# A graph-attention layer: x loaded through another queue, some small steps and one group of transposes moved

## The diff under test

The next batch's x (one DMA of 512 KB and four of 128 KB) is issued by ScalarE in step 2, after its leaky ReLU, and no longer by SyncE. ScalarE copies the f1 rows out of `side_ps` in step 9 instead of step 10; the stores to DRAM stay in step 10. VectorE sums f1 in step 9 instead of step 10. The four bias additions on GpSimd go from two in step 15 and one in each of the next batch's steps 0 and 1 to one in each of steps 14 and 15 and two in step 0. TensorE transposes the fourth chunk of an A block after the first instead of after the second matmul chunk of its step. Quarter loads and stores go in the order 0, 2, 1, 3.

```diff
-    SUM_STEPS = [10, 14]
+    SUM_STEPS = [9, 14]
     ROWS_STEP = 9
+    COPY_ROWS_STEP = 9
     STORE_F1_STEP = 10
-    ADD_STEP = 15
+    ADD_STEPS = [14, 15]

+        def load_x(eng, b):
+
+            wait(eng, xn_done, BLOCKS * (b - 1))
+            wait(eng, x_added, CHUNKS * (b - 1))
+            eng.dma_start(x_in[:, b % 2, 0:A_BLOCKS, :], a_rows(x[b])).then_inc(x_landed[b % 2], 16)
+            for q in (0, 2, 1, 3):
+                eng.dma_start(x_in[quad(q), b % 2, A_BLOCKS:, :], b_rows(x[b], q)).then_inc(x_landed[b % 2], 16)

 # SyncE
             def store_out(b):
...
-                for q in range(QUADS):
+                for q in (0, 2, 1, 3):
...
-            load_x(0)
+            load_x(sp, 0)
...
-                if n == LOAD_X_STEP and b + 1 < B:
-                    load_x(b + 1)

 # GpSimd
-                if n == ADD_STEP:
-                    add_bias(b, 0)
-                    add_bias(b, 1)
-                if n < 2 and b > 0:
-                    add_bias(b - 1, 2 + n)
+                if n in ADD_STEPS:
+                    add_bias(b, ADD_STEPS.index(n))
+                if n == 0 and b > 0:
+                    add_bias(b - 1, 2)
+                    add_bias(b - 1, 3)

 # ScalarE
-            def store_f1(b):
+            def copy_rows(b):
                 act.wait_ge(rows_made, b)
                 act.copy(f_rows[:], side_ps[0:BLOCKS, 0:P]).then_inc(rows_copied, 1)
+
+            def store_f1(b):
                 act.wait_ge(rows_copied, b)
...
+                if n == LOAD_X_STEP and b + 1 < B:
+                    load_x(act, b + 1)
+                if n == COPY_ROWS_STEP and b + 1 < B:
+                    copy_rows(b + 1)
                 if n == STORE_F1_STEP and b + 1 < B:
                     store_f1(b + 1)

 # TensorE
-                if k < TOTAL and IS_A[k]:
-                    todo = [None, (k, AT_BANKS), (k + 1, 0), (k + 1, 1), (k + 1, 2)]
-                else:
-                    todo = [(k + 1, 0), (k + 1, 1), (k + 1, 2)]
-                for c in range(max(CHUNKS, len(todo))):
-                    if j >= 0 and c < CHUNKS:
+                todo = [(k, AT_BANKS)] if k < TOTAL and IS_A[k] else []
+                if k + 1 < TOTAL and IS_A[k + 1]:
+                    todo += [(k + 1, c) for c in range(AT_BANKS)]
+                for c in range(CHUNKS):
+                    if j >= 0:
                         multiply_chunk(j, c)
-                    if c < len(todo) and todo[c] and todo[c][0] < TOTAL and IS_A[todo[c][0]]:
+                    if c < len(todo):
                         transpose_chunk(*todo[c])
```

More of the change, by code:

```diff
@@ L234, in load_b @@
                                      ).then_inc(b_landed[slot], 16)
[L236 to L240, removed]
-                for q in range(QUADS):
-                    sp.dma_start(x_in[quad(q), b % 2, A_BLOCKS:, :], b_rows(x[b], q)).then_inc(x_landed[b % 2], 16)
             def load_bias():
```

## The computation

```python
h = einsum('bnf,fo->bno', x, W)
f1 = h @ a1
f2 = h @ a2
e = f1 + swapaxes(f2, 1, 2)
e = where(e >= 0, e, 0.2 * e)
attention = softmax(adj * e, axis=1)
out = einsum('bij,bjo->bio', attention, h) + bias + x
```

## Where the time went without the edit

| | |
|---|---|
| median of three executions | 702.21 us (701.88 to 704.32) |
| the profiled execution | 706.48 us, span 704.7 us |
| mean granted TensorE clock in it | 0.961 |
| TensorE matmul busy | 624.8 us (89%) |
| VectorE busy | 538.9 us (76%) |
| ScalarE busy | 528.4 us (75%) |
| GpSimd busy | 295.2 us (42%) |
| DMA traffic | 160.09 MB, mean 227 GB/s |

### One profiled run, no edit

One profiled execution on the slowest core, in us unless ns is written; L12 is line 12 of the kernel. 1 busy time (PEld: TensorE's weight loads), 2 busy tenths in 40 slices (PEclk: granted clock), 3 DMA queues, 4 the chain that ended last, 5 costly groups with the idle time before them and its releaser, 6 DMA issues.

```text
span 704.7 us, 8231 instructions
## 1 busy us (share of the span) xinstructions
PE 624.8 (89%) x2332; PEld 337.4 (48%) x2332; DVE 538.9 (76%) x1264; ACT 528.4 (75%) x429; POOL 295.2 (42%) x390
## 2 busy tenths in 40 slices
PE   4879786997999889979899989999799987999997
PEld 3544333554545444545445545555444544455544
DVE  3638894886788958886588976888778885888883
ACT  3938786877599758985489875997769976798881
POOL 0008842077331944246442475317733185330003
PEclk9979998998999999999899999999999998999999
DMA  9999999998799968999389996999979996897022
GB/s 258 263 290 251 288 252 239 263 256 213 238 223 293 229 192 261 240 277 251 108 262 260 262 250 201 236 270 247 242 239 210 291 241 157 266 228 222 1 60 60
DMA packets 244982, 160.09 MB, mean 227 GB/s; under 512 B 12432, under 2 KB 244040, under 8 KB 244040
## 3 DMA queue, kind: packets, MB, share of 16 engines
q1 hardware_dynamic: 242960, 151.89, 87.2%
q10 hardware_dynamic: 1976, 7.66, 3.1%
HBM read 151.06 MB, written 8.45 MB: 226 GB/s over the span
## 4 chain that ended last, share of the span: by engine, by line
PE 27%; issue 25%; POOL 16%; DVE 11%; SPq 10%; DMA 7%; ACT 5%; POOLq 0%; DVEq 0%; ACTq 0%
PE yT_ps L526 20%; DVE block L435 7%; DMA x_in<-in_x_dram 6%; PE at_ps L516 5%; SPq L242 4%; POOL xn L331 4%; POOL products L306 3%; POOL out_sb L324 3%; SPq L232 3%; ACT block L404 2%; POOL products L313 2%; POOL products L310 2%; ACT block L358 2%; DVE sq_t L445 2%; POOL folded L317 2%
## 5 line engine op out<-in xcount | busy, mean ns | idle before, releaser
L526 PE MATMUL yT_ps<-block,xn 128*128 128x512 f32 x1024 | 508.4, 613 | 26.8 <-POOL xn L331 25.4
L404 ACT ACTIVATE block<-block,neg_max 128x2048 f32<-128x2048 f32 x128 | 256.2, 2002 | 149.1 <-DVE neg_max L491 149.1
L435 DVE CUSTOM_DVE_ANT_0 block<-at_ps,block 128x512 f32<-128x512 f32 x256 | 170.3, 689 | 133.8 <-PE at_ps L516 122.1
L358 ACT ACTIVATE block<-f_all,f_new 128x2048 f32<-128x2048 f32 x128 | 254.9, 1992 | 1.7 <-DVE f_new L473 1.7
L526 PEld LDWEIGHTS yT_ps<-block,xn 128*128 128x128 f32 x1024 | 172.6, 195 | 155.1 <-issue 80.1
L331 POOL TENSOR_TENSOR xn<-x_in,z_inv 128x128 f32<-128x128 f32 x128 | 52.2, 408 | 365.4 <-DVE z_inv L451 365.4
L516 PEld LDWEIGHTS at_ps<-ident,adj_a 128*128 128x128 f32 x1024 | 134.2, 147 | 146.7 <-issue 131.6
L516 PE MATMUL at_ps<-ident,adj_a 128*128 128x128 f32 x1024 | 159.9, 283 | 10.1 <-DMA adj_a<-in_adj_dram 7.1
L435 DVE CUSTOM_DVE_ANT_0 block<-sq_t,block 128x1024 f32<-128x1024 f32 x128 | 165.8, 1329 | 0.0
L445 DVE STREAM_TRANSPOSE sq_t<-adj_b 128x1024 f32<-128x1024 f32 x128 | 150.5, 1214 | 6.8 <-DMA adj_b<-in_adj_dram 6.6
L306 POOL TENSOR_TENSOR products<-x_in,wa_rows 128x512 f32<-128x512 f32 x56 | 75.4, 1347 | 20.7 <-DMA x_in<-in_x_dram 20.7
(11 more groups left out here) (28 smaller groups left out, 59.8 us busy)
## 6 DMA issues: line engine op xcount, KB each, us to landing
adj_a<-in_adj_dram SPq DMA_DIRECT2D x128, 512.0 KB, 7.1
adj_b<-in_adj_dram SPq DMA_DIRECT2D x512, 128.0 KB, 3.8
f_all<-f_dram ACTq DMA_DIRECT2D x7, 1024.0 KB, 4.9
x_in<-in_x_dram SPq DMA_DIRECT2D x8, 512.0 KB, 8.3
x_in<-in_x_dram SPq DMA_DIRECT2D x32, 128.0 KB, 6.1
out_dram<-out_sb SPq DMA_DIRECT2D x7, 512.0 KB, 3.4
out_dram<-out_sb SPq DMA_DIRECT2D x28, 128.0 KB, 3.1
bias_sb<-in_L_gnn_bias_dram SPq DMA_DIRECT2D x1, 512.0 KB, 5.8
```

Source lines behind the costliest of these rows:

```text
L358: act.activation(block[:, k % BLOCK_BUFS, :], f1_all[:, b % 2, :], ACT.Prelu, bias=f_new[:, b % 2, 1, slot:slot + 1], scale=1.0, alpha=SLO ...
L404: act.activation(E, E, ACT.Exp, bias=neg_max[:, k % 4:k % 4 + 1], scale=1.0, accum_out=z_sum[:, k % 4:k % 4 + 1]).then_inc(exp_done, 1)
L435: dve.tensor_tensor_reduce(rows, at, rows, 1.0, NEG_BIG, ALU.mult, ALU.max, part_max[:, k % 4, part:part + 1]).then_inc(s_done, 1)
L526: pe.matmul(yT_ps[:, c, :], xn[:, k % (LAG + 1), :], block[:, k % BLOCK_BUFS, cols(c)], start=(n == 0), stop=(n == BLOCKS - 1)).then_inc(m ...
```

## On the chip

The edit saved 8.2% of the run time.

The kernel after the change takes 647.01 us (642.84 to 647.89, four runs) against 703.27 us before: ratio 0.9176, 95% interval 0.9113 to 0.9239. The prediction was 675 us, with a range of 663 to 690: right in direction, and half of the gain was missed.

A forecast was written before the change was run, and what follows sets the result against it. TensorE was taken to bound the main loop, matmuls filling 89% of the span. Terms 21 + 9 + 2 + 4 - 7 = 29 us less gave 673 us; 675 was forecast, range 663 to 690.

The forecast's parts named there:

- The rows: Step 10: TensorE's wait for the bank holding the f1 rows goes when ScalarE copies them in step 9; 21 us.
- the clock behind the wait: Behind step 10's wait, two matmul instructions run at a lower clock; about 1.5 us less per batch, 9 us together.
- The wait for x: GpSimd's first product with x: x lands sooner, GpSimd loses less of 3.10 us; some 4 us of 25.4 go.
- a queue of its own: The reason given for x's 4 us: on its own queue x should land sooner than through SyncE.
- The cost of issuing on ScalarE: Issuing x costs ScalarE 2.2 to 4 us per batch; TensorE stalls 1 us in each of seven batches, 7 us.
- The strongest way to the other side: Issues block ScalarE 6.6 us in seven batches, TensorE's clock falls: 46 us cost against 36 gained, about 712; slower 0.05.
- The earlier fourth transpose: TensorE's transpose of an A block's fourth chunk, moved earlier, only gives VectorE slack; no term in the sum.
- The f1 sum in step 9: The sum leaves the front of step 10's residual: about 0.35 us each, 2 us gained in six batches.
- freed time might turn into other waits: Freed time may partly turn into waits for xn, so 675 us was expected against the sum's 673.

## Afterwards

### Why the prediction was only half right

**The rows: right, but the clock behind the wait was sized from one batch.** The prediction took off 21 us of waiting of TensorE for the bank that holds the f1 rows, and 9 us for the slow clock behind it, together 30 us. With the copy moved to step 9 alone, the stretches with this wait, from GpSimd's scaling of block 10 to that of block 11, took 25.3 us over six batches instead of 61.7: 36.4 us. 21.1 us of that are the wait, so about 15 us are clock, 2.6 us per batch instead of 1.5. The estimate came from one batch, and one of the milder. Two stretches right behind the wait, in the kernel before (start and end, length, busy times of TensorE's matmuls, its weight loads, VectorE, ScalarE and GpSimd, granted clock, DMA share, GB/s):

```profile
170.00:177.00 7.00, 6.61 (x21) 4.49 (x22) 2.18 (x7) 4.23 (x5) 4.38 (x7) 0.57 0.31 98
...
341.00:347.00 6.00, 6.00 (x19) 3.73 (x19) 1.39 (x6) 3.99 (x3) 3.75 (x6) 0.52 0.02 4
```

A mean clock of 0.57 over 7 us and 0.52 over 6 us is the lower level, 1.2 GHz, nearly all the time: about 3 us lost in each. TensorE had been idle for 3.52 us just before. The size differs between executions: with the same six stalls of 3.52 us left in place and only x issued earlier, the clock's part was 13.1 us in one kernel's trace (x through ScalarE) and 8.3 us in the other's (x first in SyncE's order), because the clock stayed at full behind one and behind two of the stalls. One of these, the 6 us right behind a stall of 3.52 us with x first in SyncE's order:

```profile
330.54:336.54 6.00, 6.00 (x29) 3.85 (x30) 3.71 (x11) 4.00 (x3) 4.09 (x6) 1.00 0.52 164
```

So 9 us lies within what such stalls cost, and this term alone explains at most 6 us of the error. The Trainium skill (TensorE: Matmul & The Clock Gate, Part 1) has 1.2 GHz after idling and 2.4 GHz under load; the trace agrees on the two levels, but not every stall of this length was followed by the lower one.

**The wait for x: right in kind, over three times too small.** The prediction gave x's earlier landing 4 us, reading only the 3.10 us that GpSimd lost in one batch; over six batches GpSimd lost 20.7 us there. The stretches concerned, from the scaling of block 4 to that of block 7, took 99.4 us before and 85.3 after: 14.1 us. GpSimd works in order, so the first product of the next batch, waiting for x, also held back the scaled x of the block in hand, and with it TensorE; in one batch of the kernel before TensorE stood still for 3.77 us there and then ran at the low clock:

```profile
315.48 1.58 PE L526 MATMUL yT_ps<-block,xn 128*128 128x512 f32 x2 [3.77 <-POOL xn L331]
316.86 1.06 PE L516 MATMUL at_ps<-ident,adj_a 128*128 128x128 f32 x4
317.71 1.89 PE L526 MATMUL yT_ps<-block,xn 128*128 128x512 f32 x2
```

The reason given, a queue of its own, was wrong. Put ahead of the adj loads in SyncE's old queue, x gave 685.02 us, through ScalarE's queue 687.75 us, and both took 85.5 us in these stretches.

**The cost of issuing on ScalarE: wrong.** The prediction charged 2.2 to 4 us per batch to ScalarE and 7 us in all to TensorE, since ScalarE has no gap there. With x moved to ScalarE alone, its activations followed each other every 1.9 to 2.0 us with the five issues (2.55 us) beside them, and the kernel became faster by 1.6% (687.75 us against 701.1). No cost was found. The strongest way to the other side, 712 us, rested on it and fell too.

**The earlier fourth transpose: wrong.** The prediction said that it gives VectorE slack and nothing else, a term of nothing. Alone it gave 685.7 us against 700.05. Added to rows and x it brought 652.86 us down to 644.94 (medians measured at different times); in the traces six batches took 9.8 us less, 9.7 of them (342.4 to 332.7) outside the two long stalls. VectorE got the chunk 0.85 us sooner; VectorE works in order and so reached the next steps sooner, the residual of step 10 among them, for which TensorE waits in each batch: that wait fell from 7.9 to 2.7 us. The other 4.5 us lie mostly between the scalings of blocks 12 and 13 (23.8 to 20.1 us). The slip was to call a waiting engine slack while the bounding engine waits for it a step later.

**The f1 sum in step 9: wrong in sign, as far as the traces show.** 2 us were expected from a shorter way to the residual. VectorE now waits up to 0.73 us per batch for GpSimd's last fold, 5.2 us in all, in the step before, and so reaches the residual later. The kernel with rows, x and transpose but the sum left in step 10 spent 4.3 us less in six batches, and TensorE's wait for the residual was 2.7 us against 6.1. The medians, 644.94 and 647.01 us, were measured at different times and aren't told apart; that the sum is the cause is read from the traces, and was not run alone. The bias additions and the order of the quarter loads and stores were not run alone either.

**The main cause.** TensorE stood still for less time, and ran at the higher clock where the long stalls had been. Over the same six batches and 1733 matmuls its idle time fell from 41.9 to 7.5 us and its busy time from 464.3 to 440.3, at a mean clock of 0.96 before and 1.00 after: 58.4 us of the 59.8 us between the two profiled executions. By parts: copying the f1 rows a step earlier 36.4 us, x issued earlier 14.1 us where it is used and 2.6 us in other steps, the earlier transpose 9.7 us, less 4.3 us for the rest of the change. They are read along one chain of kernels, so that they add up to 58.4 within rounding is no check of its own; the check is that the rows took 25.3 us at their place and x 85.5 at its place, both alone and together. Rows and x alone, on the unchanged transposes, took 652.86 us and kept the clock at 1.00 from 190 us on.

Moved singly, the parts do not add up to the whole: in the traces the rows alone gained 26.1 us over six batches, x alone 18.7, the transpose alone 22.8 (in the fastest of its four executions). The rows alone left TensorE to stall more for x, 9.9 us in the stretches with x; why x came later against the work there is open. The transpose alone also shortened the stalls for the rows, which the chain counts under the rows.

**What the total got wrong.** In the prediction's own terms: the wait for the rows 21 us, and 21.1 were measured; the clock behind it 9, and 15.3; x 4, and 16.7; the cost of issuing 7, and none; the transpose nothing, and 9.7; the sum 2 gained, and 4.3 lost with the rest of the change. The steps that failed are x's term, the charge for issuing and the transpose taken for slack: together they hid 29 us of gain, all that the sum fell short by, since the 6 us too little for the clock and the 6 us too much for the f1 sum cancel each other. The forecast of 675 us went 2 us above its sum of terms because freed time might turn into other waits. With both causes of long stalls removed it did not; the trades found, 9.9 us with the rows alone and 2.9 us with the transpose alone, were both with the wait for x, which the change removed too.

### What to carry to other kernels

Where TensorE bounds a loop and stands still for several us, count the stall and then read the granted clock behind it in every batch, not in one: here that was another 8 to 15 us on 21, depending on the execution. Look on in-order engines for instructions that wait for the next stage's data in front of this stage's work, and issue those transfers earlier; which queue issues them was of no matter here. Order work on the bounding engine by who waits for its result next, even where that waiter has slack on average.

### What the runs showed of the hardware

- Five DMA issues on ScalarE's queue, 2.55 us in all, ran beside its activations and delayed none (activations every 1.9 to 2.0 us).
- The same five issues took SyncE 0.39 + 3.22 us ahead of the adj loads, and 0.96 + 5.61 us right behind them.
- Behind most, not all, of TensorE's stalls of 2.66 to 3.96 us in the main loop the granted clock fell to half, for some 3 to 6 us. Behind the stalls of 3.52 us for the rows it fell in six of six batches in the kernel before, in five of six with x through ScalarE alone and in four of six with x first in SyncE's order alone; behind those of 2.66 us with the transpose alone in three of six.
- Behind TensorE's waits of at most 1.3 us for the residual it didn't: the kernel with rows and x kept 1.00 over 450 us with such a wait in each batch.
- Executions of the kernel before took from 690.76 us at a mean clock of 0.975 to 707.91 us at 0.959; the four of the kernel with rows and x, without long stalls in the loop, took 652.54 to 655.42 us, all at 0.987.
